# MoE slots of a four-stage transformer kernel rounded to 32 an expert instead of 64

### Which function is being tuned?

```python
x = x + attn_a(layernorm(x))
x = x + ffn(layernorm(x))
x = x + attn_b(layernorm(x))
x = x + ffn(layernorm(x))

def ffn(x):                       # 8 experts, 2 of them for a token, I = 688
    xf = x.reshape(-1, 256)
    top_vals, top_idx = jax.lax.top_k(xf @ router_w.T, 2)
    top_w = jax.nn.softmax(top_vals, axis=-1)
    combine = jnp.sum(jax.nn.one_hot(top_idx, 8) * top_w[..., None], axis=1)
    out = jnp.zeros_like(xf)
    for e in range(8):
        h = jax.nn.silu(xf @ Wg[e].T) * (xf @ Wu[e].T)
        out = out + combine[:, e:e + 1] * (h @ Wd[e].T)
    return out.reshape(x.shape)
```

### Which lines change?

An expert's slots are rounded up to 32 and no longer to 64. The list of tiles becomes 18: five whole tiles (W), then whole and triple tiles by turns (W T W T W T W T), then five pairs (P). A triple holds 32 slots of one expert, 32 of a second, 64 of a third; its first expert reads the weights in SBUF, the other two are fetched, and TensorE works on four column tiles of 32 (the third expert's 64 slots are two of them). VectorE makes one more list (the single quarters). The first pair (LONE) gets its gate and up weights in two halves, because both buffers are in use by triples before it. All loops over tiles are unrolled, row numbers of each tile get a column of their own in SBUF, and GpSimd asks for them ahead of the scatter, no longer behind the landing of the last one.

```diff
-HALF = P // 2
-HALVES = (ROUTED - E) // HALF + E
+HALF, QUART = P // 2, P // 4
 WHOLE_T = (ROUTED - E * (P - 1) + P - 1) // P
-PAIR_T = (HALVES - 2 * WHOLE_T + 1) // 2
-SLOTS_T = WHOLE_T + PAIR_T
+QUARTS = (ROUTED - E) // QUART + E - 4 * WHOLE_T
+SINGLES = E
+HALVES = (QUARTS - SINGLES + 2) // 2
+TRIPLE_T = SINGLES // 2
+PAIR_T = (HALVES - TRIPLE_T) // 2
 BEFORE = (B - 1) * S * TOPK
 FULL_T = (BEFORE - E * (P - 1) + P - 1) // P
 LATE_T = WHOLE_T - FULL_T
-SLOTS = E * T + (2 * SLOTS_T - ROUTED // HALF) * HALF
+assert LATE_T == TRIPLE_T and TRIPLE_T + 2 * PAIR_T == HALVES and 2 * HALVES + SINGLES > QUARTS
+KINDS = "W" * FULL_T + "WT" * LATE_T + "P" * PAIR_T
+SLOTS_T = len(KINDS)
+UNITS = WHOLE_T + HALVES + SINGLES
+SPARE = 8
+SLOTS = E * T + 2 * SPARE * QUART
...
-        second_up = [[R2[:, 4448:4448 + GU], xnT[:, :, :].rearrange("p k s -> p (k s)")[:, 0:GU]],
-                     [PTR[:, 0:GU], PTR[:, GU:2 * GU]]]
-        second_down = [[XN[:, 0:4 * D], XN[:, 4 * D:6 * D]],
-                       [vaug[:, :], xnT[:, :, :].rearrange("p k s -> p (k s)")[:, GU:GU + 2 * D]]]
+        xnf = xnT[:, :, :].rearrange("p k s -> p (k s)")
+        other_up = [[PTR[:, 0:GU], PTR[:, GU:2 * GU]], [xnf[:, 0:GU], R2[:, 4448:4448 + GU]]]
+        other_down = [[XN[:, 0:4 * D], XN[:, 4 * D:5 * D], PTR[:, 2 * GU:2 * GU + D]],
+                      [vaug[:, :], R2[:, 4448 + GU:4448 + GU + D], xnf[:, GU + IH:GU + IH + D]]]
+        first_half = [[wob[:, :, :].rearrange("p k n -> p (k n)")[:, 0:IH], rope[:, :, :].rearrange("p a s -> p (a s)")[:, 0:IH]],
+                      [xnf[:, GU:GU + IH], XN[:, 5 * D:5 * D + IH]]]
...
             hidden_t_vector(l, 2, 0)
-            tile_vector(l, 3, 1, 1)
+            hidden_vector(l, 3, 0)
+            hidden_vector(l, 3, 1)
             halves_vector(l)
+            hidden_t_vector(l, 3, 1)
+            singles_vector(l)
             hidden_vector(l, 4, 0)
             hidden_vector(l, 4, 1)
             weights_vector(l)
...
+            k, at = KINDS[:i].count(KINDS[i]), WHOLE_T + HALVES
+            if KINDS[i] == "W":
+                return [(k, slice(0, P))]
+            if KINDS[i] == "T":
+                return [(at + 2 * k, slice(0, QUART)), (at + 2 * k + 1, slice(QUART, HALF)), (WHOLE_T + k, slice(HALF, P))]
+            at = WHOLE_T + TRIPLE_T + 2 * k
+            return [(at, slice(0, HALF)), (at + 1, slice(HALF, P))]
         def landed(i, n, p):
...
+            return 16 * sum(len(units_of(j)) for j in range(p, i + 1, 2))
...
+                nc.sync.dma_start(xs[part, p, :], xs_d[bass.ds(r, part.stop - part.start), :]).then_inc(s[f"xs{p}"], 16)
+        LONE = KINDS.index("P")
+        def others_of(i):
+            units = [u for u, _ in units_of(i)][1:]
+            return [(units[-1], 0)] + [(u, 1) for u in units[:-1]] if KINDS[i] == "T" else [(units[0], (i - LONE) % 2)]
+        def fetched(l, i, m):
+            n = sum(m in [k for _, k in others_of(j)] for j in range(i + 1) if KINDS[j] != "W")
+            every = sum(m in [k for _, k in others_of(j)] for j in range(SLOTS_T) if KINDS[j] != "W")
+            return n + (every if l == 3 else 0)
+        def expert_sync(u):
+            return nc.sync.value_load(eid[0:1, u:u + 1], min_val=0, max_val=E - 1)
+        def fetch_up_sync(l, i):
+            if i > FULL_T + 1:
+                nc.sync.wait_ge(FF[l]["gu"], 4 * (i - 1))
+            for u, m in others_of(i):
+                e = expert_sync(u)
+                for kk in range(KD):
+                    nc.sync.dma_start(other_up[m][kk], dr["wgu"][bass.ds(e, 1), kk * P:(kk + 1) * P, :].rearrange("o p n -> (o p) n")
+                                      ).then_inc(s_up[m], 16)
+        def fetch_down_sync(l, i):
+            if i > FULL_T + 1:
+                nc.sync.wait_ge(FF[l]["down"], i - 1 if i != LONE else i)
+            for u, m in others_of(i):
+                e = expert_sync(u)
+                nc.sync.dma_start(other_down[m][0][0:CH[0], :], dr["wd4"][bass.ds(e, 1)].rearrange("o p n -> (o p) n")
+                                  ).then_inc(s_dn[m], 16)
+                for c in range(2):
+                    nc.sync.dma_start(other_down[m][1 + c][0:CH[5], :],
+                                      dr["wd2"][bass.ds(e, 1), :, c * D:(c + 1) * D].rearrange("o p n -> (o p) n")
+                                      ).then_inc(s_dn[m], 16)
+        def lone_first_sync(l):
+            e = expert_sync(others_of(LONE)[0][0])
             for kk in range(KD):
...
+                for gu in range(2):
+                    nc.sync.dma_start(first_half[kk][gu],
+                                      dr["wgu"][bass.ds(e, 1), kk * P:(kk + 1) * P, gu * I:gu * I + IH].rearrange("o p n -> (o p) n")
+                                      ).then_inc(s_lone, 16)
+        def lone_rest_sync(l):
+            e = expert_sync(others_of(LONE)[0][0])
+            nc.sync.wait_ge(FF[l]["gu"], 4 * LONE - 2)
+            for kk in range(KD):
+                for gu in range(2):
+                    nc.sync.dma_start(other_up[0][kk][:, gu * I:gu * I + IH],
+                                      dr["wgu"][bass.ds(e, 1), kk * P:(kk + 1) * P, gu * I + IH:(gu + 1) * I].rearrange("o p n -> (o p) n")
+                                      ).then_inc(s_up[0], 16)
+        def up_landed(l, i, m):
+            lone = 0 if m else (i >= LONE) + (l == 3)
+            return 32 * (fetched(l, i, m) + lone)
...
         def load_rows(l, i, p):
             units = units_of(i)
-            many = P // len(units)
             for u, part in units:
+                many = part.stop - part.start
                 r = nc.gpsimd.value_load(row[0:1, bass.ds(u, 1)], min_val=0, max_val=SLOTS - many)
-                nc.gpsimd.dma_start(rows[part, p:p + 1], rows_d[l][bass.ds(r, many), 0:1],
+                nc.gpsimd.dma_start(rows[part, i:i + 1], rows_d[l][bass.ds(r, many), 0:1],
                                     allow_slow_non_contiguous=True).then_inc(FF[l][f"row{p}"], 16)
         def tile_gpsimd(l, i, n, p, nxt=True):
             s = FF[l]
             g = nc.gpsimd
             g.wait_ge(s[f"row{p}"], landed(i, n, p))
+            if nxt:
+                load_rows(l, i + 2, p)
             g.wait_ge(s["y_e"], i + 1)
-            g.indirect_dma_start(y_d[:, :], bass.IndirectOffsetOnAxis(ap=rows[:, p:p + 1], axis=0),
+            g.indirect_dma_start(y_d[:, :], bass.IndirectOffsetOnAxis(ap=rows[:, i:i + 1], axis=0),
                                  yo[:, p, :], None).then_inc(s[f"ys{p}"], 16)
-            if nxt:
-                g.wait_ge(s[f"ys{p}"], 16 * (n + 1))
-                load_rows(l, i + 2, p)
...
+        def columns_of(i):
+            if KINDS[i] == "P":
+                return [(HALF, P, others_of(i)[0][1])]
+            return [(QUART, HALF, 1), (HALF, HALF + QUART, 0), (HALF + QUART, P, 0)]
+        def mixed_up(l, i, n, p, e):
+            nc.tensor.wait_ge(FF[l]["x_e"], i + 1)
+            nc.tensor.wait_ge(FF[l]["hid"], 2 * i)
+            if i == LONE:
+                nc.tensor.wait_ge(s_lone, 64 * (2 if l == 3 else 1))
+            else:
+                for _, m in others_of(i):
+                    nc.tensor.wait_ge(s_up[m], up_landed(l, i, m))
+            own = columns_of(i)[0][0]
             for half in range(2):
+                if i == LONE and half == 1:
+                    nc.tensor.wait_ge(s_up[0], up_landed(l, i, 0))
                 for gu in range(2):
                     bk = BK[2 * half + gu]
                     for kk in range(KD):
                         o = gu * I + half * IH
-                        nc.tensor.matmul(bk[HALF:P, 0:IH], xsT[:, p, kk, HALF:P], second_up[p][kk][:, o:o + IH],
-                                         start=kk == 0, stop=kk == KD - 1, skip_group_check=True)
-                        last = nc.tensor.matmul(bk[0:HALF, 0:IH], xsT[:, p, kk, 0:HALF],
+                        for lo, hi, m in columns_of(i):
+                            w = other_up[m][kk][:, o:o + IH]
+                            if i == LONE:
+                                w = other_up[m][kk][:, gu * I:gu * I + IH] if half else first_half[kk][gu]
+                            nc.tensor.matmul(bk[lo:hi, 0:IH], xsT[:, p, kk, lo:hi], w,
+                                             start=kk == 0, stop=kk == KD - 1, skip_group_check=True, tile_position=(0, lo))
+                        last = nc.tensor.matmul(bk[0:own, 0:IH], xsT[:, p, kk, 0:own],
                                                 wgu[:, bass.ds(e * (KD * GU) + (kk * GU + o), IH)],
                                                 start=kk == 0, stop=kk == KD - 1, skip_group_check=True)
-                    last.then_inc(s["gu"], 1)
-        def pair_down(l, i, n, p, e):
+                    last.then_inc(FF[l]["gu"], 1)
+        def mixed_down(l, i, n, p, e):
             s = FF[l]
             nc.tensor.wait_ge(s["hte_v"], i + 1)
             nc.tensor.wait_ge(s["hte_s"], i + 1)
```

(190 more changed lines are left out.)

17 lines of the change are left out of this document (1 added, 16 removed).

### Where does the old version spend its time?

One profiled execution on the slowest core, in us unless ns is written; L12 is line 12 of the kernel. 1 busy time (PEld: TensorE's weight loads), 2 busy tenths in 40 slices (PEclk: granted clock), 3 DMA queues, 4 the chain that ended last, 5 costly groups with the idle time before them and its releaser, 6 DMA issues.

```text
span 820.3 us, 15448 instructions
## 1 busy us (share of the span) xinstructions
PE 694.0 (85%) x5078; PEld 497.5 (61%) x5079; DVE 366.8 (45%) x975; ACT 261.4 (32%) x575; POOL 251.9 (31%) x333
## 2 busy tenths in 40 slices
PE   4999999889479999999708499888878999999980
PEld 3777787777347676555406377666655766655540
DVE  4456564867524312112345688576463431121212
ACT  2116153356332322222122244434443232222211
POOL 2550502333124121222233222252642521222323
PEclk9999999999879999999958699999997999999995
DMA  7379980569661567988431641120401153398824
GB/s 206 70 218 362 290 184 16 114 235 326 184 161 60 165 209 253 288 273 294 125 116 51 189 105 38 37 70 9 173 20 56 58 162 117 121 297 265 297 81 158
DMA packets 59967, 132.37 MB, mean 161 GB/s; under 512 B 10971, under 2 KB 38619, under 8 KB 57771
## 3 DMA queue, kind: packets, MB, share of 16 engines
q1 hardware_dynamic: 48353, 100.30, 41.1%
q0 software_dynamic: 7792, 29.39, 10.1%
q10 hardware_dynamic: 3760, 1.87, 0.8%
HBM read 97.38 MB, written 33.46 MB: 159 GB/s over the span
## 4 chain that ended last, share of the span: by engine, by line
PE 60%; DMA 14%; DVE 9%; issue 5%; ACT 4%; POOL 3%; SPq 2%; POOLq 1%; ACTq 0%; DVEq 0%
PE bank L1044 10%; DMA rows_out<-R,XN 9%; PE bank L1632 9%; PE bank L1674 6%; PE bank L491 5%; PE bank L1659 4%; PE bank L1690 3%; PE bank L481 3%; PE bank L1645 2%; DMA R<-slots_in 2%; PE bank L618 2%; PE bank L476 2%; PE bank L575 2%; PE bank L539 1%; PE bank L541 1%
## 5 line engine op out<-in xcount | busy, mean ns | idle before, releaser
L1731 DVE TENSOR_TENSOR R<-R,bank 128x344 f32<-128x344 f32 x80 | 41.0, 513 | 155.1 <-PE bank L1676 88.0
L1676 PE MATMUL bank<-wgu,R 128*64 x352 | 106.5, 455 | 0.0
L1600 POOL DMA_DIRECT2D XN<-row_of_slot x62 | 33.8, 546 | 205.2 <-issue 188.0
L1632 PE MATMUL bank<-wgu,R 128*128 x288 | 90.5, 466 | 0.4 <-issue 0.3
L1632 PEld LDWEIGHTS bank<-wgu,R 128*128 128x128 f32 x288 | 54.6, 196 | 26.9 <-issue 3.6
L688 ACT ACTIVATE PTR<-bank 128x512 f32<-128x512 f32 x96 | 50.4, 598 | 58.0 <-PE bank L541 57.9
L1738 DVE COPY R<-bank 112x512 f32<-112x512 f32 x40 | 27.6, 691 | 90.7 <-PE bank L1645 90.6
L1709 ACT ACTIVATE R<-bank 128x344 f32<-128x344 f32 x80 | 36.4, 457 | 99.1 <-PE bank L1676 60.2
L957 POOL TENSOR_SCALAR_AFFINE_SELECT PTR<-PTR 128x512 f32<-128x512 f32 x64 | 39.5, 643 | 85.1 <-ACT PTR L688 84.9
L1692 PE MATMUL bank<-R 112*64 (+1 forms) x264 | 60.7, 379 | 0.0
L1608 POOL DMA_INDIRECT rows_out<-R,XN x40 | 40.0, 1000 | 59.8 <-ACT R L1723 50.0
(11 more groups left out here) (219 smaller groups left out, 1555.2 us busy)
## 6 DMA issues: line engine op xcount, KB each, us to landing
PTR<-in_wgu SPq DMA_DIRECT2D x24, 688.0 KB
wgu<-in_wgu SPq DMA_DIRECT2D x10, 1376.0 KB, 11.7
slots_in<-wgu POOLq DMA_DIRECT2D x1, 8704.0 KB, 26.7
row_of_slot<-in_unused POOLq DMA_DIRECT2D x2, 4352.0 KB, 18.2
R<-in_wgu SPq DMA_DIRECT2D x10, 688.0 KB, 4.1
xnT<-in_wgu SPq DMA_DIRECT2D x10, 688.0 KB, 6.2
vaug<-in_wd SPq DMA_DIRECT2D x12, 448.0 KB, 5.1
XN<-in_wd SPq DMA_DIRECT2D x10, 448.0 KB, 5.2
```

Of the source, the lines that this page charges most:

```text
L1632: last = nc.tensor.matmul(BK[2 * half + gu][:, 0:IH], xsT[:, p, kk, :], wgu[:, bass.ds(e * (KD * GU) + (kk * GU + gu * I + half * IH), IH) ...
L1676: last = nc.tensor.matmul(bk[0:HALF, 0:IH], xsT[:, p, kk, 0:HALF], wgu[:, bass.ds(e * (KD * GU) + (kk * GU + o), IH)], start=kk == 0, stop ...
L1731: v.tensor_tensor(hh[:, half * IH:(half + 1) * IH], sg[:, half * IH:(half + 1) * IH], BK[2 * half + 1][:, 0:IH], ALU.mult).then_inc(s["hid ...
```

### How fast was the old version?

| what | before |
|---|---|
| median of 3 runs | 821.01 us (817.62 to 828.88) |
| the profiled execution: time, span | 821.98 us, 820.3 us |
| TensorE matmul, busy | 694.0 us (85%) |
| VectorE, ScalarE, GpSimd, busy | 366.8, 261.4, 251.9 us |
| mean granted TensorE clock | 0.941 of full speed |
| DMA | 132.37 MB, mean 161 GB/s |
| chain that ended last | TensorE 60%, DMA 14%, VectorE 9% of the span |

### Did it help?

Slower: a run takes 2.8% more time than it did.

With the change the kernel took 846.85 us (median of four runs, 846.26 to 852.54) beside 824.16 us for the kernel before on the same chip: 1.0283 times as long, 95% interval 1.0226 to 1.0339. The profiled execution took 847.15 us and its span is 845.2 us, 24.9 us over the span before.

A forecast was written before the change was run, and what follows sets the result against it. The prediction took TensorE to set the pace in the pair tiles, 8.39 us a tile. It summed 821 - 33.6 + 18 + 3 - 4 = 804 us, with a range of 789 to 820 us.

The forecast's parts named there:

- Two tiles fewer a layer are worth 33.6 us: Pair tiles, TensorE setting the pace: two tiles fewer in each of two layers, 4 x 8.39 = 33.6 us less.
- A triple costs no more than a pair: Triple's products on TensorE: four column tiles of 32 work side by side, 0.23 us for four at once.
- The strongest way to slower: Triple's column tiles not side by side with different weights: 7 us more for each of eight triples, 860 us; slower: 0.06.
- The wait at the first triple: First triple's rows behind 2.8 MB of weights in SyncE's queue: 9 us of wait a layer, 18 us in all.
- Later triples and pairs, "a little waiting", 3 us: Later triples need 4.1 MB in two steps of 8.39 us, 246 GB/s: a little waiting, 3 us in all.
- GpSimd's row numbers, 4 us at the end of layer 1: Layer 1: GpSimd no longer waits for each scatter to land, estimated at 4 us less at the layer's end.

### Why was the prediction wrong?

The forecast was 804 us, and the kernel got slower, 846.85 us beside 824.16 us. The main cause is that TensorE waits for the weights of the other experts: with these fetched once a layer and not for every triple and pair, and all products left in, the kernel took 809.33 us instead of 846.85 us, 37.5 us less. Point by point:

**Two tiles fewer a layer are worth 33.6 us,** by four steps of 8.39 us. This held. With the transfers out of the way (weights once a layer, the copy moved, two tiles' rows ahead of the weights) the kernel took 802.78 us beside 825.25 us for the kernel before. In its profile the tiles from the hidden transposes of tile 4 on took 111.19 us and 114.24 us where they had taken 124.46 us and 125.88 us, 24.9 us less for both layers, and the two steps at the first triple were still 2.2 us and 5.2 us over 2 x 8.39 us, together 32.3 us.

**A triple costs no more than a pair.** This held: four column tiles start 0.29 us after the last four, and a triple's step takes 8.47 us where a pair's takes 8.39 us. The strongest way to slower, that these products take twice as long, was not what happened.

**The wait at the first triple, estimated at 18 us for both layers.** Its cause held: the rows of that tile stand in SyncE's queue behind 2.8 MB of weights. The steps there took 17.71 us and 17.99 us, beside 8.1 us for the step of a whole tile there before, which is 19.5 us in all. That the size came out is in part luck: the waits themselves are 6.84 us and 7.00 us, 13.8 us, and some 4.7 us of the rest are products at the lower clock, which the sum did not have. What was not foreseen is that this wait moves when its cause is moved: with those rows issued first the kernel took 848.26 us, since the next tile's rows then waited 7 us behind 4.2 MB. Only with both tiles' rows first did it go.

**Later triples and pairs, "a little waiting", 3 us.** This is the step that failed. It measured 36 us: the steps behind the first triple's are 24.9 us longer in layer 1 and 11.3 us longer in layer 3 than the same steps when nothing is fetched for them (8.2 to 8.5 us each). The prediction spread 4.1 MB (4.2 MB by the 2.1 MB of an expert) over two steps, 246 GB/s, and put 3 us beside it without a sum; at the 225 GB/s that it used for the first triple, 4.1 MB take 18.2 us, 1.4 us more than two steps, some 9 us for the six later triples alone. And a transfer can't use all of the two steps. A triple takes both weight buffers, each is free only when the last triple's gate and up products are done, and SyncE issues in order, so that a fetch whose buffer is free stands behind another one that still waits. Three stretches of the kernel after, in the table by stretch, layer 1, show how unevenly the DMA engines worked:

```profile
302.00:310.00 8.00, 8.00 (x84) 4.74 (x83) 1.46 (x4) 1.96 (x5) 1.58 (x2) 1.00 0.22 71
310.00:318.00 8.00, 8.00 (x40) 5.79 (x42) 1.53 (x3) 1.96 (x5) 3.10 (x5) 1.00 0.81 291
318.00:326.00 8.00, 3.72 (x56) 2.21 (x56) 1.20 (x2) 1.04 (x3) 1.57 (x2) 1.00 1.09 426
```

71 GB/s while the second triple's weights may not be fetched yet, and then 426 GB/s while TensorE waits for them. They were issued from 310.48 us on, and TensorE was ready for them at 321.73 us. The kernel before had the same demand a step, but a pair takes one buffer and not both, and its first two pairs' weights were fetched several tiles ahead; it never waited for weights.

Into these stretches falls the 4.5 MB copy of GpSimd that numbers layer 3's unused slots, which the prediction did not look at. The timeline of all engines of the kernel after, layer 1:

```profile
310.48 0.87 SPq L1623 DMA_DIRECT2D PTR<-in_wgu  x2
...
314.18 0.56 POOL L1668 DMA_DIRECT2D row_of_slot<-in_unused  x1
```

TensorE went on at 332.04 us; the copy, issued just behind the weights, took 19.4 us. With the copy moved behind the layer the kernel took 836.69 us, and the 10.3 us wait was gone; and in layer 3, where no such copy runs, the second triple's step took 8.71 us in the kernel after itself, and not 21.13 us. So of the weights' waits a part is a collision, and the larger part is not: with the copy moved and the rows of the first triple and of the tile behind it ahead of the weights, fetching every tile's weights still cost 22.6 us (825.41 us against 802.78 us). How much of that is the late release of the buffers, and how much SyncE's order, was not told apart by a run. The trace shows the order at work at the third pair of layer 1, in the timeline of all engines of the kernel after:

```profile
383.75 0.45 PE L1768 MATMUL bank<-wgu,R 128*64 x1
...
392.94 0.92 SPq L1623 DMA_DIRECT2D PTR<-in_wgu  x2
...
402.05 0.81 PE L1766 MATMUL bank<-PTR,R 128*64 128x344 f32 x1 [5.18 <-DMA PTR<-in_wgu]
```

The first pair's last gate or up product ended at 384.20 us, and with it the buffer was free. But SyncE first waited for the down products ahead, issued two pairs' down weights from 387.70 to 391.56 us, and came to the third pair's gate and up weights 8.7 us late, at 392.94 us; TensorE waited 5.18 us for them.

The Trainium skill, in "DMA: Bandwidth & Descriptors", section "Issuing engines are not separate DMA queues", says that transfers started by the scalar, sync or gpsimd engine run on the same 16 engines and interleave. The trace agrees: GpSimd's copy of 19.4 us held up SyncE's weights.

**The clock was not in the sum.** After the longest waits for transfers the products ran at the lower clock for a while: behind the 7.00 us for the first triple's rows in layer 3, where the granted clock is 0.65 from 693 to 700.6 us, a whole tile's gate and up products took 7.04 us where they take 4.63 us elsewhere. The Trainium skill, in "TensorE: Matmul & The Clock Gate", section "HAM oscillation — how this bites in real kernels", describes products that start cold after each wait for a DMA. The trace agrees: behind the wait of 10.31 us the groups of four products start up to 0.57 us apart, and 0.29 us later on.

**GpSimd's row numbers, 4 us at the end of layer 1.** From the last tile's down product to the next norm's first transposes it was 23.8 us before and 18.2 us after, 5.6 us less. No run undid this part alone.

Together: -33.6 + 19.5 + 36.2 - 5.6 = +16.5 us, of the 24.9 us by which the profiled spans differ. Of the rest, 8.4 us had come before layer 1's first tile began, where attention a is the same program (the lower clock told at the end is part of it); between the layers, where attention b is the same program, 4.0 us were given back; 2.4 us came behind the last tile's hidden transposes in layer 3, and the remaining 1.6 us are spread over the other steps.

### What carries over to other kernels?

A tile saved is worth its step only if what the remaining tiles fetch still arrives in time. The rate to look at is not bytes by step time: it is the bytes by the time from the release of their buffer, or from the place in an in-order queue where their issue stands, to their first use, with every other transfer of that time counted in. Small transfers that the next step needs, such as a tile's input rows, go into a queue ahead of megabytes that are needed later, and all of them do, as the wait otherwise moves to the next one.

### What did the runs show of the hardware that was not expected?

In the profile of the kernel after, TensorE's clock falls in the midst of attention a, behind a wait of 1.77 us that ends at 60.16 us, and in code that the change doesn't touch. The kernel before has a wait of 1.77 us at the same place, and its clock stays at 1.00. The table by stretch of the kernel after, and of the kernel with the copy moved, weights fetched once a layer and two tiles' rows ahead of them:

```profile
60.00:80.00 20.00, 18.55 (x81) 15.49 (x81) 8.54 (x20) 6.38 (x18) 1.59 (x3) 0.66 1.02 400
```

```profile
60.00:80.00 20.00, 17.64 (x130) 14.93 (x130) 12.44 (x28) 9.85 (x28) 1.78 (x3) 1.00 1.01 400
```

TensorE is as busy in both, with 81 matmul records in the one and 130 in the other. Four of the eight profiled executions have the lower clock there, the one of the kernel before does not, and no edit bears on that stage. Layer 1's first tile starts at 238.71 to 241.53 us in the four that have it and at 233.53 to 234.85 us in the other changed kernels, so I estimate that it costs some 5 us. What makes the clock fall there is open, and so is how many of the executions without a profile have it.
